# Edge sums from feature-major attributes, and 25 zero fills of 1 MB ahead of the loop

## The chip, the cores and the metric

The kernel runs on one core of one Trainium2 chip. The metric is device time in microseconds. A core has five engines that run programs of their own: PE (TensorE, matrix products and transposes), DVE (VectorE), ACT (ScalarE), POOL (GpSimd) and SP (SyncE, which here only issues DMAs). They share SBUF (128 partitions) and PSUM (8 banks here, each 128 x 512 float32) and wait for each other on semaphores. 16 DMA engines move data between memory and SBUF; SP, ACT and POOL issue the transfers.

## What is computed

50,000 nodes and 25,000 edges, each with 128 float32 features; the edges are sorted by their target `dst`, and `dst` is 50000 times the square of a uniform number, so low nodes have many edges. Layer 0 averages the attributes of the edges that arrive at a node and feeds a two-layer perceptron; layer 1 is an attention over edges. Each ends with a residual sum and a normalization.

```python
dst = minimum((50000 * uniform(25000) ** 2.0).astype(int32), 49999)     # then sorted
sums = segment_sum(edge_attr, dst, num_segments=50000)
counts = segment_sum(ones(25000), dst, num_segments=50000)
agg = sums / maximum(counts, 1.0)[:, None]
h = relu(concatenate([x, agg], axis=-1) @ W1 + b1)
x = layernorm(x + h @ W2 + b2)                                            # layer 0
...                                                                        # layer 1: q, k, v of x,
x = layernorm(x + attn_out @ out_w.T + out_b)                              # softmax by target
```

## The kernel before

Edges go in 49 groups of 512 (EG; padded to 25,088), nodes in 98 groups of 512 (NG). A table in memory (`table_scratch`, 50,000 x 128 float32) holds first the edge means by node and later layer 0's result.

**Setup.** SP loads the edge targets, the identity and the attributes of groups 0 to 3. DVE works out from the targets a mask (1 where an edge has the target of the edge before it), the reciprocals of the counts and the indices. The masks (`same_scratch`, L275) and the reciprocals (`rcount_scratch`, L279) go out to memory, and come back as rows (`mask_load`, L285) and as columns (L291). Then SP stores the bias parts (L304), which DVE makes (L725 to L729), and loads eight weights (L313). ACT issues seven small loads and then zero fills of the table, 49 in all, of 0.5 MB each: 13 ahead of its loop (L494 to L498, from `zeros`, a tile of 512 columns that is read twice in each fill, so that a row of a transfer is 2 KB), the others inside it (L509), three for each four groups.

**Edge sums** (49 groups). SP loads a group's attributes edge by edge (`attr_load`, L268: 128 x 4 rows of 512 B), four groups ahead. PE transposes them into PSUM (L969) and spreads the mask row over all partitions with a matmul (L972); ACT copies the mask to SBUF as bfloat16 (L513); DVE runs a scan, sum = mask * sum + attribute, along the edges (L742); PE transposes the sums back (L980); DVE scales two of the four tiles with the reciprocals (L748) and ACT the other two (L519) into `rows`, which holds all groups. The last edge of each target then has the mean. POOL scatters the rows of a group into the table with four indirect DMAs (L410), once the fills that they need are counted in `zeroed`. The order is written out by hand: `steps` runs a body with a lag between stages, with a hardware loop unrolled by 8 in the middle.

**Node loop** (98 groups). SP loads means (`an`, `mean_load`, L361) and `x` (L370) up to four groups ahead, after the waits for scattered groups and fills; group 3's load waits for all scans too, since the bfloat16 mask lies in a slot of `an`. PE transposes (L999) and multiplies (L1013, L1024), the others normalize, SP stores `x1` into the table (L382) and `o2` into the output (L393). Before `mean_load(0)` SP issues eight loads for layer 1 (`layer1_loads`, L333 and L336, groups 0 to 3). PE enters the loop after all means, the weights and the split of w1 by DVE (L756, L758).

**Edge loop** (49 groups). POOL gathers rows of the table, PE, DVE and ACT do the attention with scans of the same kind (L845, L923, L928), POOL scatters into the output.

## Time and profile before

| | us |
|---|---|
| median of 3 runs | 1322.15 |
| lowest and highest | 1320.78, 1326.81 |
| span of the profiled execution (first to last instruction) | 1316.5 |
| first scan of the edge sums starts | 33.25 |
| last scan of the edge sums ends | 136.58 |
| first transpose of the node loop | 140.16 |

Busy in the profiled execution: PE 1081.6 us, DVE 1081.2, ACT 917.1, POOL 818.0. The profile is one execution; its own time by the clock of the runs isn't known, only its span, which lies 5.65 us under the median of the runs. A time like "fill issue 1.34" is how long the issuing engine was held by one DMA issue; "landing" is from the start of the issue to the last byte. Spans of PE carry modelled ends.

### The profile page before, as it was taken

How to read it: one execution, taken by the hardware profiler on the slowest of the kernel's cores; microseconds unless marked ns; L12 is line 12 of the kernel's file. 1: busy time of each engine (PE TensorE's matmuls, PEld its weight loads, DVE VectorE, ACT ScalarE, POOL GpSimd, SP SyncE). 2: the span in 40 equal slices, each digit the busy share in tenths (PEclk: the TensorE clock that was granted, in tenths of full speed). 3: DMA queues.
4: the chain of work that ended last, by engine and by line, in shares of the span. 5: the costliest groups of instructions: out<-in, count | busy, mean ns of one | idle time of the engine just before them, and what ended most of it. 6: DMA issues, size and time to landing. Idle time of an engine off the chain costs nothing. (4 is left out here: it accounts for less than half of the span.)

```text
span 1316.5 us, 26379 instructions
## 1 busy us (share of the span) xinstructions
PE 1081.6 (82%) x5888; PEld 788.1 (60%) x5888; DVE 1081.2 (82%) x3658; ACT 917.1 (70%) x2055; POOL 818.0 (62%) x792
## 2 busy tenths in 40 slices
PE   1787899999999999999999188877777777777762
PEld 0555688888888888888888145544444444444442
DVE  3888488998989898898989379999888878887882
ACT  0555478898988889898889455676646665666582
POOL 0677777777777741221212664777777777777776
PEclk9888899999999999999999598999989998999885
DMA  7999567767777776665655321112111212222111
GB/s 264 342 328 330 179 180 219 223 213 230 221 230 230 229 216 184 196 190 186 197 184 176 110 51 43 36 45 46 50 52 51 56 53 55 55 56 56 49 41 36
DMA packets 145073, 193.89 MB, mean 147 GB/s; under 512 B 36459, under 2 KB 70744, under 8 KB 145018
## 3 DMA queue, kind: packets, MB, share of 16 engines
q1 hardware_dynamic: 105998, 123.63, 30.7%
q0 software_dynamic: 25088, 43.70, 12.0%
q10 hardware_dynamic: 13932, 26.02, 5.6%
q14 instruction: 43, 0.35, 0.1%
q8 instruction: 12, 0.20, 0.1%
HBM read 97.82 MB, written 102.96 MB: 153 GB/s over the span
## 5 line engine op out<-in xcount | busy, mean ns | idle before, releaser
L417 POOL DMA_INDIRECT rows<-table_scratch,gather_i x196 | 197.2, 1006 | 250.2 <-SPq L386 192.6
L417 POOL DMA_INDIRECT attr_sb<-table_scratch,src_idx x196 | 209.3, 1068 | 78.7 <-issue 74.7
L410 POOL DMA_INDIRECT out<-an,out_idx x196 | 216.3, 1104 | 64.7 <-issue 61.3
L410 POOL DMA_INDIRECT table_scratch<-rows,scatter_i x196 | 194.4, 992 | 97.1 <-issue 50.6
L1024 PE MATMUL bank<-w_sb,hT 128*128 128x128 f32 x1568 | 201.1, 281 | 0.0
L1024 PEld LDWEIGHTS bank<-w_sb,hT 128*128 128x128 f32 x1568 | 182.4, 191 | 22.2 <-issue 22.2
L550 ACT ACTIVATE o<-o,nb,rs 128x128 f32<-128x128 f32 x392 | 160.8, 487 | 0.0
L601 ACT ACTIVATE xT<-bank 128x512 f32<-128x512 f32 x49 | 29.3, 597 | 164.5 <-PE bank L1046 164.5
L565 ACT ACTIVATE hT<-bank,b_sb 128x512 f32<-128x512 f32 x196 | 122.4, 676 | 5.4 <-PE bank L1013 5.4
L557 ACT ACTIVATE x<-x,nb,rs 128x128 f32<-128x128 f32 x294 | 123.0, 486 | 2.6 <-DVE nb L779 2.6
L534 ACT ACTIVATE x_hi<-bank 128x512 fp32r<-128x512 f32 x98 | 58.6, 598 | 69.0 <-PE bank L999 69.0
L1043 PE MATMUL bank<-ident,attr_sb 128*128 128x128 f32 x196 | 32.9, 293 | 84.0 <-DMA attr_sb<-table_scratch,src_idx 84.0
L1043 PEld LDWEIGHTS bank<-ident,attr_sb 128*128 128x128 f32 x196 | 23.0, 146 | 119.8 <-DMA attr_sb<-table_scratch,src_idx 91.6
L1013 PE MATMUL bank<-x_hi,w_hi 128*128 128x512 f32 x196 | 85.1, 434 | 0.0
L794 DVE BATCH_NORM_STATS2 st<-x 128x6 f32<-128x128 f32 x392 | 84.7, 278 | 0.0
L813 DVE BATCH_NORM_STATS2 st<-o 128x6 f32<-128x128 f32 x392 | 82.2, 272 | 0.3
L593 ACT ACTIVATE an<-xn,nb,rs 128x128 f32<-128x128 f32 x196 | 80.2, 489 | 0.4 <-DVE nb L873 0.4
L894 DVE TENSOR_TENSOR xn<-bank,rows 128x512 f32<-128x512 f32 x49 | 33.9, 691 | 55.5 <-PE bank L1073 55.5
L1013 PE MATMUL bank<-a_hi,w_hi 128*128 128x512 f32 x196 | 77.1, 393 | 0.0
L1013 PE MATMUL bank<-x_hi,w_lo 128*128 128x512 f32 x196 | 76.9, 392 | 0.0
L742 DVE TENSOR_TENSOR_SCAN sumT<-an,sumT,bank 128x512 f32<-128x512 bf16 x48 | 61.3, 1277 | 18.5 <-ACT an L513 16.9
L776 DVE TENSOR_TENSOR x_lo<-bank,x_hi 128x512 fp32r<-128x512 f32 x98 | 67.6, 690 | 10.8 <-ACT x_hi L534 10.7
(157 smaller groups left out, 2868.2 us busy)
## 6 DMA issues: line engine op xcount, KB each, us to landing
table_scratch<-zeros ACTq DMA_DIRECT2D x49, 512.0 KB, 6.8
an<-table_scratch SPq DMA_DIRECT2D x98, 256.0 KB
xn<-x SPq DMA_DIRECT2D x98, 256.0 KB
table_scratch<-x SPq DMA_DIRECT2D x98, 256.0 KB
out<-o SPq DMA_DIRECT2D x98, 256.0 KB
attr_sb<-attr SPq DMA_DIRECT2D x48, 256.0 KB
reset_sb<-reset_scratch SPq DMA_DIRECT2D x49, 128.0 KB, 3.0
table_scratch<-rows,scatter_i POOLq DMA_INDIRECT x196
```

The source lines that it names most:

```text
L410: pool.indirect_dma_start(out=target, out_offset=bass.IndirectOffsetOnAxis(ap=index[:, j:j + 1], axis=0), in_=source(j), in_offset=None, b ...
L417: pool.indirect_dma_start(out=target(j), out_offset=None, in_=source, in_offset=bass.IndirectOffsetOnAxis(ap=index[:, j:j + 1], axis=0), b ...
L550: i = nc.scalar.activation(o2[:, m, j, :], o2[:, m, j, :], ACT.Identity, bias=nb2[:, m, j:j + 1], scale=rs2[:, m, j:j + 1])
L557: i = nc.scalar.activation(x1[:, m, j, :], x1[:, m, j, :], ACT.Identity, bias=nb1[:, m, j:j + 1], scale=rs1[:, m, j:j + 1])
L565: i = nc.scalar.activation(hT[:, m % 2, c, :], banks[2 + 2 * (m % 2) + c][:, :], ACT.Relu, bias=b1_sb[:, c:c + 1])
L593: i = nc.scalar.activation(o3[:, m, j, :], z3[:, m, j, :], ACT.Identity, bias=nb3[:, m, j:j + 1], scale=rs3[:, m, j:j + 1])
L742: V.tensor_tensor_scan(sumT[:, k, :], same_sb[:, k % 2, :], banks[k % 2][:, :], start, ALU.mult, ALU.add).then_inc(s["a_scan"], 1)
L776: V.tensor_tensor(x_lo[:, k % 2, :], banks[0][:, :], x_hi[:, k % 2, :], ALU.subtract)
L794: i = V.bn_stats(st1[:, kz % 2, j, :], x1[:, kz, j, :])
L813: i = V.bn_stats(st2[:, kr % 2, j, :], o2[:, kr, j, :])
L1013: i = T.matmul(bank[:, :], left, right[:, m % 2, :], start=(n == 0), stop=(n == 5))
L1024: i = T.matmul(bank[:, j * P:(j + 1) * P], hT[:, m % 2, c, j * P:(j + 1) * P], w2_sb[:, c, :], start=False, stop=(c == 1 and j == TILES - 1))
```

## The change

The attributes arrive already transposed: the host side lays them out as 49 groups of 128 features x 512 edges, padded with zeros. `attr_load` brings a group straight to the scan's layout (128 rows of 2 KB), for all 49 groups, and waits for the scan of four groups back instead of the transposes. PE's transposes L969, the tail tile, ACT's mask copy and DVE's scalings go; the scan reads the mask from PSUM (float32) and the attributes from SBUF; ACT scales all four tiles. The reciprocals are copied from PSUM by ACT instead of DVE, behind the fills.

The table's zero fills become 25 of up to 1 MB (the last 0.43 MB), from a tile of 2048 columns that borrows `mx`, 8 KB a row of a transfer. ACT issues all of them in a row ahead of its loop and waits for none. They count in three semaphores by region (fills 0 and 1, 2 to 9, 10 to 24); POOL's scatters wait for region 0 and, by the group's last target, for the others; `mean_load` waits for the regions it reads. DVE waits for all and refills `mx` before the edge loop.

The bias parts are made by POOL instead of DVE, and `layer1_loads` of groups 0 to 3 move from before `mean_load(0)` to node group 12. The wait of `mean_load` for all scans goes.

```diff
-ZROWS = -(-NODES // (EG * P))
+ZROWS = 16
 ZSTEP = P * ZROWS
+ZNUM = -(-NODES // ZSTEP)
+ZREGIONS = (0, 2, 10, ZNUM)
...
+        def region_zeroed(r):
+            return 16 * (ZREGIONS[r + 1] - ZREGIONS[r]) + (1 if r else 0)
...
             def attr_load(g, k):
-                wait(sp, s["a_T"], g - 3)
+                wait(sp, s["a_scan"], g - 3)
                 stand(sp, "gate_sp")
-                sp.dma_start(attr_sb[:, k, :, :],
-                             attr[bass.ds(g * GROUP, GROUP), :].rearrange("(j p) f -> p j f", p=P))\
+                sp.dma_start(attr_sb[:, k, :], attrT[bass.ds(g, 1), :, :].rearrange("g p e -> (g p) e"))\
                     .then_inc(attr_in[k], 16)
...
             def mask_load(g, k):
-                wait(sp, s["a_T"], g - 3)
+                wait(sp, s["a_same"], g - 3)
...
-            for g in range(4):
-                layer1_loads(g, g)
-
             sp.wait_ge(s["needs_made"], 1)
...
-                sp.wait_ge(s["zeroed"], node_zeros(g, k))
-                if isinstance(g, int) and g == 3:
-                    sp.wait_ge(s["a_scan"], EG)
+                if isinstance(g, int):
+                    for r in range(len(zero_out)):
+                        if last_fill(node_base(g) + GROUP) > ZREGIONS[r]:
+                            sp.wait_ge(zero_out[r], region_zeroed(r))
+                else:
+                    for r in range(len(zero_out)):
+                        sp.wait_ge(zero_out[r], region_zeroed(r))
...
             def node_io(g, k, _=None):
+                if isinstance(g, int) and g == 12:
+                    for q in range(4):
+                        layer1_loads(q, q)
...
                     pool.wait_ge(s["a_mean"], g + 1)
-                    pool.wait_ge(s["a_mean_act"], g + 1)
-
-                    pool.wait_ge(s["zeroed"], pool.value_load(need_zeroed[:, g:g + 1], min_val=1, max_val=EG))
+                    pool.wait_ge(zero_out[0], region_zeroed(0))
+                    fills = [pool.value_load(need_zeroed[r - 1][:, g:g + 1], min_val=1, max_val=region_zeroed(r))
+                             for r in (1, 2)]
+                    pool.wait_ge(zero_out[1], fills[0])
+                    stand(pool, "gate")
+                    pool.wait_ge(zero_out[2], fills[1])
...
             act.wait_ge(s["zeros_set"], 1)
-            act.wait_ge(s["rows_in"], 32)
...
+            def zero_fill(z):
+                region = sum(z >= first for first in ZREGIONS[1:])
+                base = z * ZSTEP
+                if base + ZSTEP <= NODES:
+                    act.dma_start(table_d[base:base + ZSTEP, :].rearrange("(p r) f -> p (r f)", p=P), zeros)\
+                        .then_inc(zero_out[region], 16)
...
+            for z in range(ZNUM):
+                zero_fill(z)
+            act.wait_ge(s["setup_t"], 5)
+            for b in range(2):
+                nc.scalar.activation(rcount_t[:, b * (ET // 2):(b + 1) * (ET // 2)],
+                                     banks[6][:, b * P:b * P + ET // 2], ACT.Copy).then_inc(s["rcount_set"], 1)
...
-                    for j in range(TILES // 2, TILES):
+                    for j in range(TILES):
                         i = nc.scalar.activation(rows[:, bass.ds(h, 1), j, :].rearrange("p g f -> p (g f)"),
-                                                 banks[6 + m % 2][:, j * P:(j + 1) * P], ACT.Copy,
+                                                 banks[2 + m % 2][:, j * P:(j + 1) * P], ACT.Copy,
                                                  scale=rcount_t[:, bass.ds(h * TILES + j, 1)])
...
             def sums(g, k, _=None):
+                dve.wait_ge(s["a_same"], g + 1)
+                dve.wait_ge(attr_in[k], slot_count(g, k, 16))
+                wait(dve, s["a_back"], g - 3)
+                wait(dve, s["a_scan"], g)
+                start = 0.0 if isinstance(g, int) and g == 0 else sumT[:, (k - 1) % 4, GROUP - 1:GROUP]
+                V.tensor_tensor_scan(sumT[:, k, :], banks[4 + k % 2][:, :], attr_sb[:, k, :], start,
+                                     ALU.mult, ALU.add).then_inc(s["a_scan"], 1)
...
             steps(dve, NG, 6, node_dve)
 
+            for r in range(len(zero_out)):
+                dve.wait_ge(zero_out[r], region_zeroed(r))
+            V.memset(mx[:, 0, 0:1], -FAR).then_inc(s["e_carry"], 1)
...
             def edge_sums(g, k, _=None):
                 if inside(g, EG):
...
                     wait(pe, s["a_scan"], g - 1)
-                    for j in range(TILES):
-                        src = attr_tail[:, j, :] if last else attr_sb[:, k, j, :]
-                        T.transpose(banks[k % 2][:, j * P:(j + 1) * P], src, ident[:, :])
-
                     pe.wait_ge(same_in[k], slot_count(g, k, 16))
                     T.matmul(banks[4 + k % 2][:, :], ones3[0:1, :], same_row[:, k, :], start=True, stop=True)\
-                        .then_inc(s["a_T"], 1)
+                        .then_inc(s["a_same"], 1)
```

## Rows read from the trace of the kernel before

**Rows 1.** The page, busy time of each engine over the span.
```profile
PE 1081.6 (82%) x5888; PEld 788.1 (60%) x5888; DVE 1081.2 (82%) x3658; ACT 917.1 (70%) x2055; POOL 818.0 (62%) x792
```

**Rows 2.** Busy time by stretch: PE, PEld, DVE, ACT, POOL, granted clock, DMA share, GB/s.
```profile
22.00:28.00 6.00, 0.76 (x3) 0.10 (x1) 0.00 (x0) 0.00 (x0) 0.00 (x0) 1.00 1.07 400
...
50.00:70.00 20.00, 15.34 (x81) 10.44 (x79) 15.43 (x27) 11.24 (x28) 15.13 (x17) 0.83 1.02 321
70.00:90.00 20.00, 17.32 (x83) 12.02 (x84) 16.18 (x30) 10.21 (x26) 15.41 (x16) 0.74 1.02 328
...
200.00:250.00 50.00, 50.00 (x318) 41.57 (x317) 44.97 (x213) 45.08 (x111) 38.43 (x39) 1.00 0.72 220
```

**Rows 3.** Timeline from the start: start, length, instruction, count, idle before and releaser.
```profile
0.91 0.48 DVE L670 MEMSET zeros<- 128x512 f32 x1 [0.91 <-PEq L1116]
...
3.88 27.36 ACTq L491 DMA_DIRECT2D table_scratch<-zeros  x13
...
24.09 1.62 SPq L313 DMA_DIRECT2D b_sb<-b  x1
...
31.32 1.28 ACT L513 ACT_TABLE_LOAD   x1 [31.32 <-issue]
...
33.25 1.22 DVE L742 TENSOR_TENSOR_SCAN sumT<-an,bank 128x512 f32<-128x512 bf16 x1 [13.58 <-ACT an L513]
...
34.58 1.28 DVE L742 TENSOR_TENSOR_SCAN sumT<-an,sumT,bank 128x512 f32<-128x512 bf16 x1
...
36.43 0.60 PE L972 MATMUL bank<-xd,ones 1*128 1x512 bf16 x1
...
36.96 1.11 PE L980 MATMUL bank<-ident,sumT 128*128 128x128 f32 x4
...
39.16 1.12 POOL L410 DMA_INDIRECT table_scratch<-rows,scatter_i  x1 [37.66 <-ACT rows L519]
```

**Rows 4.** The zero fills' issues between 18 and 36 us, and their landing.
```profile
L491 ACTq DMA_DIRECT2D table_scratch<-zeros x12: 542/1341/1722, 18.5 to 35.7; - x12
...
DMA to landing us min/median/max: 3.9/6.7/7.6
```

**Rows 5.** DMA issues: count, KB of each, us from issue to landing.
```profile
hT<-dst_row SPq DMA_DIRECT2D x1, 98.0 KB, 2.5
...
b_sb<-b SPq DMA_DIRECT2D x1, 1.0 KB, 6.7
```

**Rows 6.** Groups of instructions between 32 and 138 us: busy, mean ns, idle before.
```profile
L410 POOL DMA_INDIRECT table_scratch<-rows,scatter_i x78 | 76.0, 974 | 61.1 <-ACT rows L519 38.6 <-issue 18.9 <-DVE rows L748 1.5
L742 DVE TENSOR_TENSOR_SCAN sumT<-an,sumT,bank 128x512 f32<-128x512 bf16 x48 | 61.3, 1277 | 18.5 <-ACT an L513 16.9 <-issue 0.7 <-PE bank L980 0.6
...
L519 ACT ACTIVATE rows<-bank,rcount_t 128x128 f32 (+1 forms) x98 | 30.6, 364 | 26.8 <-PE bank L980 26.4
```

**Rows 7.** Timeline of the edge sums between 60 and 70 us.
```profile
61.72 0.66 PE L980 MATMUL bank<-ident,sumT 128*128 128x128 f32 x4 [1.01 <-DVE sumT L742]
...
67.50 0.38 SPq L268 DMA_DIRECT2D attr_sb<-attr  x1
...
68.12 0.36 SPq L285 DMA_DIRECT2D xd<-same_scratch  x1
...
69.03 0.38 SPq L268 DMA_DIRECT2D attr_sb<-attr  x1
```

**Rows 8.** Timeline from the end of the edge sums to the node loop.
```profile
134.44 0.65 SPq L370 DMA_DIRECT2D xn<-x  x1
...
135.30 1.28 DVE L742 TENSOR_TENSOR_SCAN sumT<-an,sumT,bank 128x512 f32<-128x512 bf16 x1
...
140.16 1.09 PE L999 MATMUL bank<-ident,xn 128*128 128x128 f32 x4 [2.87 <-DMA xn<-x]
```

**Rows 9.** The chain that ended last, a scan of the edge loop with float32 operands.
```profile
1262.67 1.26 DVE sumT L928
```

More of the change, by code:

```diff
@@ L193, in build @@
         attr_in = [sem(f"attr_in{k}") for k in range(4)]
-        zero_out = [sem(f"zero_out{k}") for k in range(ZFILLS)]
+        zero_out = [sem(f"zero_out{k}") for k in range(len(ZREGIONS) - 1)]
         dst_in = [sem(f"dst_in{k}") for k in range(4)]
@@ L486, in _ @@
             act.wait_ge(s["zeros_set"], 1)
-            act.wait_ge(s["rows_in"], 32)
-            def zero_fill(z, done):
-                base = min(z * ZSTEP, NODES - ZSTEP) if isinstance(z, int) else z * ZSTEP
-                act.dma_start(table_d[bass.ds(base, ZSTEP), :].rearrange("(p a b) f -> p a (b f)", p=P, b=4),
-                              zeros[:, :].unsqueeze(1).to_broadcast((P, ZROWS // 4, 4 * P))).then_inc(done, 16)
-            for z in range(3):
-                zero_fill(z, s["zero_first"])
@@ L496, in _ @@
-            act.wait_ge(s["rcount_in"], 16)
-            for z in (*range(3, ZFIRST), EG - 1):
-                zero_fill(z, s["zero_first"])
-            act.wait_ge(s["setup_c"], 7)
-            def mean_act(g, k, q):
-                if isinstance(g, int) and g == 3:
-                    act.wait_ge(s["zero_first"], 16 * (ZFIRST + 1))
-                    act.sem_inc(s["zeroed"], ZFIRST)
-                if 1 <= k <= ZFILLS and (not isinstance(g, int) or g < EG):
-                    if not isinstance(g, int) or g >= 4:
-                        act.wait_ge(zero_out[k - 1], slot_count(g, k, 16, 1))
-                        act.sem_inc(s["zeroed"], 1)
-                    zero_fill(q * ZFILLS + k - 1 + ZFIRST, zero_out[k - 1])
-                if inside(g, EG):
-                    act.wait_ge(s["a_T"], g + 1)
-                    wait(act, s["a_scan"], g - 1)
-                    nc.scalar.activation(same_sb[:, k % 2, :], banks[4 + k % 2][:, :], ACT.Copy)\
-                        .then_inc(s["a_same"], 1)
+            def zero_fill(z):
[4 more added lines that the diff above has]
+                        .then_inc(zero_out[region], 16)
+                else:
+                    act.dma_start(table_d[base:NODES, :].rearrange("(p r) f -> p r f", p=ZTAIL),
+                                  zeros[0:ZTAIL, 0:P].unsqueeze(1).to_broadcast((ZTAIL, (NODES - base) // ZTAIL, P)))\
+                        .then_inc(zero_out[region], 16)
@@ L656, in _ @@
             V = nc.vector
-            done = [0, 0]
+            done = [0]
             def then(ins):
@@ L719, in _ @@
             then(V.tensor_scalar(base_c, base_f, last_f, None, ALU.is_le, ALU.add, accum_out=needs[0:EG, 1:2]))
-            then(V.tensor_scalar(zbase_c, zbase_f, last_f, None, ALU.is_le, ALU.add, accum_out=needs[0:EG, 2:3]))
+            for r in (1, 2):
+                then(V.tensor_scalar(needs[0:EG, 1 + r:2 + r], last_f, float(ZREGIONS[r] * ZSTEP),
+                                     float(region_zeroed(r)), ALU.is_ge, ALU.mult))
             dve.wait_ge(s["setup_t"], 3)
-            V.tensor_scalar(needs_i[:, :], banks[7][0:1, 0:3 * P], 1.0, None, ALU.max).then_inc(s["needs_made"], 1)
@@ L755, in _ @@
+            steps(dve, EG, 0, sums)
             dve.wait_ge(s["weights_in"], 16 * 8)
@@ L951, in _ @@
             pe.wait_ge(s["setup_v"], 29)
-            for c in range(3):
+            for c in range(4):
                 i = T.transpose(banks[7][0:1, c * P:(c + 1) * P], needs[:, c:c + 1], ident[:, :])
```

119 lines of the change are left out of this document (39 added, 80 removed).

## The prediction, made before the kernel was changed

> **What bounds the kernel now.** I read the page's busy shares first, then the busy time by stretch (which stage is full of what), the timeline of the setup with its DMA issues (what the first scan waits for), and the groups of instructions of the edge sums. In the node loop from 147 us on PE is busy all the time (50.00 of 50 us), so that loop lasts as long as PE's instructions last and ends as much earlier as it starts earlier [rows 1, 2]. The change leaves it alone, and the edge loop behind it too. What can move is the time of the first node transpose, 140.16 us [rows 8].
>
> Before that stand setup and edge sums. The first scan runs at 33.25 us, and DVE stood idle for 13.58 us before it, waiting for ACT's copy of the mask, while ACT did nothing for 31.3 us but issue DMAs, 27.36 us of them the first 13 zero fills and the waits between them [rows 3]. Then 49 groups go by until the last scan ends at 136.58 us [rows 8], (136.58 - 33.25) / 49 = 2.11 us a group, with DVE doing a scan of 1.28 us and two scalings, ACT a mask copy and two scalings of 0.36, PE eight transposes and a matmul [rows 6]. The DMA engines are full all that time too (share 1.02, 321 and 328 GB/s in two stretches of it) [rows 2], so two limits lie close together.
>
> **The setup after the change.** Fills start at 3.88 us now, behind ACT's small issues; the memset of 2048 columns takes four times the 0.48 us of the one of 512, from 0.91 to 2.85, which those issues hide [rows 3]. So they start there again. What 25 fills in a row do, the stretch from 20 to 32 us shows in small. There a fill's issue takes 1.34 us in the median and up to 1.72 instead of 0.54, and it lands 6.7 us after its start (median, 7.6 at most) [rows 4]: ACT is held to the pace at which the engines drain, and 6.7 less its own issue is some four fills of 0.5 MB ahead of it. SP is held as well: its issue of a 1 KB load takes 1.62 us, about the time of a fill's, and that load lands 6.7 us after its start, like a fill, where 98 KB landed in 2.5 us before the flood [rows 3, 5]. So what SP asks for stands in line behind the fills.
>
> The Trainium skill (DMA: Bandwidth & Descriptors, section Queues, rings and completion order) speaks against that reading: each engine takes turns between the queues that have work, so SP's load would pass ACT's fills. By that rule the time would be that of the first rival below; the row of the 1 KB load disagrees with it.
>
> How the backlog grows with 1 MB fills in rows of 8 KB no row shows: in bytes it would stay at 2 MB, in number of rows (128 a fill instead of 256) reach 7 or 8 MB, in number of commands 4 MB. I take 4 MB, the middle, because about four fills and as many small SP transfers were out together; the other two are the ends.
>
> Bytes until the last fill has landed: 25.6 MB of fills, seven attribute loads of 0.26 (1.8 MB), 0.8 MB of weights, 0.6 MB of masks and indices: 28.8 MB. The flood moved 400 GB/s with rows of 2 KB and the small transfers [rows 2]; I take 405 for rows of 8 KB (ends 385 and 425). 28.8 / 0.405 = 71 us, so the last fill lands at 75 us (ends 72 and 79). A fill drains in 2.6 us. ACT gets free four fills earlier, at 65, loads its table (1.28 us [rows 3]), copies the reciprocals (two of some 0.4) and can scale from 67 us.
>
> SP in the meantime has 17 issues ahead of the load of group 4 (two mask stores, one of reciprocals, four mask rows, the reciprocals back, bias, eight weights), each now 2.6 us from about 6 us on: that load is issued at 50 and lands near 61, its mask near 63, group 5's near 69. Scans 0 to 3 are done by then, and DVE can't pass group 5 before ACT scales, as a scan waits for the transposes of three groups back and those for the scaling two groups back. When the flood ends at 75 us, about 6 of 49 scans are done.
>
> **The loop after the change.** Per group go: PE's four transposes of the attributes, ACT's mask copy, DVE's two scalings; ACT gets two more scalings. DVE: the scan alone; two scans with nothing between them started 1.33 us apart (33.25, 34.58) [rows 3]. A scan with its mask as float32 out of PSUM has no row; the edge loop's with both operands float32 takes 1.26 us, so I take no change (with 1.1 and 1.5 as ends) [rows 9]. ACT: four scalings of 0.36 us, overlapping, are under 1.45 [rows 6]. PE: four transposes take 0.66 us at the full level of the clock and 1.11 at the half one, the mask's matmul 0.60 there and some 0.36 at the full one [rows 3, 7]; the clock granted in the sums is 0.83 and 0.74 in two stretches, now one level (2.4 GHz), now the other (1.2) [rows 2]. On the half level transposes of group g-1 and the matmul of g+1 stand between two scans and make about 1.6 us a group. SP: load and mask row were issued 0.62 us apart, and 0.91 to the next load, 1.53 a group, a wait of SP's perhaps in it [rows 7]. DVE's 1.33 most of the time and 1.6 in a quarter of it: 1.40 us (ends 1.33 and 1.7). A load of 0.26 MB each 1.4 us and scatters of at most 0.064 MB each 1.27 us are under 240 GB/s, which the engines can once the fills are through.
>
> 43 groups x 1.40 = 60 us, so the last scan ends at 75 + 60.2 = 135.2 us against 136.58: 1.4 us earlier. That is all that is left of a loop that is 0.7 us a group shorter, because ACT's free time moves from 31 to 65 us and only 6 groups fit beside the fills.
>
> **Small edits.** From last scan to first node transpose it is 3.58 us now, the end of it a wait of 2.87 us for an xn load that was issued at 134.44, behind eight issues of layer-1 loads [rows 8]. Those go to node group 12, so the load comes early; left are four transposes and four scalings, 2.0 to 2.1 us: 1.5 us won. The eight issues cost SP some 5 us inside the node loop, where it waits for PE's pace three groups ahead; hidden (uncovered it would be a once-only 5 us). The bias chain on POOL hides behind the wait for means, and the refill of mx behind the loop's drain. Waiting for fills by region costs nothing here: all have landed by 75 us, before any node group is read. Scatters start at about 69 us instead of 39.16; 78 of them went out until 138 us, 1.27 us each, 5.1 for the four of a group [rows 3, 6]. Node group 3 needs eleven edge groups counted (targets are drawn as 50000 u squared and sorted, and rows up to 2048 hold a fifth of them), each counted two groups late: 13 x 5.1 = 66 us after the first, 135 us, and is due 15 us after the first node transpose, with 3 us for the load: so the node loop could start from 123 us on. That is late next, with 14 us to spare.
>
> Sum: -1.4 - 1.5 = -2.9 us on the span of 1316.5 (1313.6). The median lies 5.65 above that span; I keep the distance: **1319.3 us**.
>
> **Rivals.**
> 1. *SP's loads pass the fills, or the backlog counts rows.* For it: a fill of 8 KB rows has 128 of them instead of 256. Against: the 1 KB load [rows 3, 5]. ACT is free seven fills early, at 57, scales from 59, and is fed: 59 + 49 x 1.36 = 126, 10.6 earlier; with 1.5: 1310 us. If ACT weren't held at all, the loop would end between 105 and 123 by the bytes left, 1290 to 1307. Chance 0.25.
> 2. *Setup's small transfers stand behind nearly all fills* (slower). Masks and reciprocals each go out to memory and back, and a backlog of eight fills is 21 us a hop. It decides from where the first mask or the reciprocals land after the last fill: then no scan is done at 75 us, and the sums last 75 + 3 + 49 x 1.40 = 146.6 us, 10 later, with 1.5 back: 1331 us. If only group 4 lands after it, 45 groups are left: 138 us, 1322. Chance 0.17.
> 3. *An engine becomes the bound of the loop:* PE stays at the half level or SP's two issues a group stretch. 1.7 us a group gives 75 + 73 = 148 us and 1332 us. For it: SP's 1.53 now; against: PE has less work than now. Chance 0.13.
> 4. My forecast, 0.45, from 1312 (72 us and 1.33) to 1326 (79 us, 1.50, 43 left).
>
> A measurement of this kernel can tell about 0.5%, 6.6 us. Forecast: 0.09 faster, 0.34 same, 0.02 slower. Rival 1: 0.21 and 0.04. Rival 2: 0.06 same, 0.11 slower. Rival 3: 0.04 and 0.09. Together faster 0.30, same 0.48, slower 0.22. The range has to reach to rival 1 and just over rivals 2 and 3: 1305 to 1333.
>
> **What the new profile would show.** ACT's row of fills lasting to about 65 us with 2.6 us an issue (much shorter: rival 1); GB/s near 400 until 75; first scaling near 67; scans 0 to 3 early, then a gap until about 63, six done at 75 (none: rival 2); scans 1.33 to 1.6 apart afterwards (1.7: rival 3); the first node transpose near 137.3, about 2 us after the last scan; POOL's first scatter near 69 and no SP wait on it. I am wrong in the main if fills and loads don't share one line, or if the backlog isn't about four fills.

## The result: 1328.8 us where 1319.3 was forecast, and the profile after

| | before | after |
|---|---|---|
| median of 8 runs each | 1322.28 us | 1328.82 us (1326.27 to 1333.07) |
| after to before | | 1.0054 (1.0036 to 1.0071) |
| profiled execution, its span | 1316.5 us | 1327.4 us |
| last scan of the edge sums ends | 136.58 us | 141.69 us |
| first node transpose | 140.16 us | 144.10 us |
| last node transpose | 710.58 us | 719.12 us |
| edge loop, first transpose to last | 508.4 us | 511.0 us |

The change costs 6.5 us where 2.9 us were to be won. The two profiles lie further apart, by 10.9 us: 3.9 until the first node transpose, 4.6 more in the node loop, 2.4 in what follows, above all the edge loop. That loop isn't touched by the change and took 505.7 to 512.2 us in the profiles of all kernels below, so its share is taken here for spread of its own. Part of the 10.9 us is the kernel before: wherever a run's own time and the span of its profile are both known, the span lies 1.8 to 2.1 us below, so the profiled execution of before took about 1318.4 us (an estimate), 3.9 under its median, while after's (1329.27 us) lies near its own. I compare the kernels by the time of their first and last node transpose.

The page's busy times stand in the same order as in [rows 1]. DVE lost 24 us, PE gained 7, though it has 195 matmuls fewer on record:

```profile
PE 1088.9 (82%) x5693; PEld 783.0 (59%) x5693; DVE 1057.2 (80%) x3551; ACT 916.1 (69%) x2106; POOL 821.0 (62%) x796
```

The busy time by stretch, columns as in [rows 2]:

```profile
22.00:28.00 6.00, 0.00 (x0) 0.00 (x0) 0.00 (x0) 0.00 (x0) 0.00 (x0) 1.00 1.03 427
...
70.00:80.00 10.00, 6.33 (x20) 3.25 (x20) 4.21 (x4) 3.42 (x12) 7.56 (x9) 1.00 0.97 340
90.00:100.00 10.00, 9.95 (x32) 4.95 (x31) 8.27 (x7) 6.95 (x25) 7.66 (x8) 1.00 0.65 191
200.00:250.00 50.00, 47.43 (x288) 39.36 (x286) 40.39 (x195) 40.74 (x101) 38.42 (x39) 0.97 0.71 217
```

From 22 to 28 us nothing but the DMA engines works. From 90 to 100 PE is busy 9.95 of 10 us, while the DMA engines are at a share of 0.65: the sums are bound by PE. From 200 to 250, PE has 2.57 us without work, which it had not before.

The timeline of setup and sums (start, length, instruction, count, idle before and its releaser):

```profile
3.79 44.94 ACTq L489 DMA_DIRECT2D table_scratch<-mx  x24
...
30.52 1.23 DVE L710 TENSOR_TENSOR_SCAN sumT<-bank,attr_sb 128x512 f32<-128x512 f32 x1 [12.81 <-PE bank L928]
...
31.84 1.52 SPq L254 DMA_DIRECT2D attr_sb<-attrT  x1
...
48.76 2.27 ACTq L492 DMA_DIRECT2D table_scratch<-mx  x1
51.07 1.28 ACT L500 ACT_TABLE_LOAD   x1 [51.07 <-issue]
...
52.79 2.17 ACT L509 ACTIVATE rows<-bank,rcount_t 128x128 f32<-128x128 f32 x8
...
56.82 1.15 POOL L390 DMA_INDIRECT table_scratch<-rows,scatter_i  x1 [44.89 <-DMA table_scratch<-mx]
...
59.83 1.28 DVE L710 TENSOR_TENSOR_SCAN sumT<-bank,sumT,attr_sb 128x512 f32<-128x512 f32 x1 [23.48 <-PE bank L928]
```

Scans 0 to 3 run at 30.5 to 35.1 us, then DVE waits 23.48 us for scan 4, whose attributes were issued at 31.84 and whose mask came last. ACT is free at 51.0 instead of 65 us. The fills' issues and their landing, then the one fill issued just before SP's loads of weights and its landing, and two of these loads (count, KB of each, us from issue to landing):

```profile
L489 ACTq DMA_DIRECT2D table_scratch<-mx x24: 381/2218/4287, 3.8 to 46.6; - x24
DMA to landing us min/median/max: 9.1/28.2/32.7
...
L489 ACTq DMA_DIRECT2D table_scratch<-mx x1: 4287/4287/4287, 20.6 to 20.6; - x1
...
DMA to landing us min/median/max: 29.6/29.6/29.6
...
prob<-w SPq DMA_DIRECT2D x1, 256.0 KB, 13.2
...
qkvw_sb<-qkv_wT SPq DMA_DIRECT2D x1, 192.0 KB, 21.9
```

A fill lands 28.2 us after its issue (median): at a drain of 2.5 us each, eleven are outstanding, not four. SP's loads don't stand behind those eleven. The first of the weights (`prob`) is issued at 21.4 us, 0.8 us after a fill, and lands at 34.6, while that fill lands at 50.2. The seven behind it, all issued by 27.6 us, land one by one at 39.5, 42.1, 45.1, 47.7, 50.2, 52.7 and 55.6 us, each within 0.2 us of a fill's landing. What the engines moved between 34 and 56 us says why (queue, packets, MB, share of the 16 engines' time; the upper line is the queue of ACT's fills, the lower one SP's):

```profile
q10 hardware_dynamic: 1181, 8.60, 92.6%
q1 hardware_dynamic: 1184, 0.65, 9.7%
```

The packets are as good as equal in number, and very unequal in size: on average 7.3 KB of a fill and 0.55 KB of SP's. The engines take turns between the two queues, packet by packet. So a load of 128 rows takes about as long as a fill of 128 rows, however few bytes it has, and what it waits for is what SP itself has asked for before it. The attributes of group 4 went out behind eight loads of weights, the last of which landed at 55.6 us; that is the wait in front of scan 4.

The steady state after the flood:

```profile
82.02 0.60 PE L928 MATMUL bank<-xd,ones 1*128 1x512 bf16 x1
...
82.56 1.11 PE L935 MATMUL bank<-ident,sumT 128*128 128x128 f32 x4
...
83.61 0.60 PE L928 MATMUL bank<-xd,ones 1*128 1x512 bf16 x1
...
140.41 1.28 DVE L710 TENSOR_TENSOR_SCAN sumT<-bank,sumT,attr_sb 128x512 f32<-128x512 f32 x1 [0.30 <-PE bank L928]
...
144.10 1.12 PE L952 MATMUL bank<-ident,xn 128*128 128x128 f32 x4 [1.23 <-ACT rows L509]
```

Mask matmul 0.60 us, four transposes 1.11, one behind the other: 1.60 us from group to group. Both lengths are those of the half level of the clock [rows 3], at which the kernel before starts its sums too; from 38 us on before's four transposes take 0.66 us most of the time. And the place in the node loop where PE stood still, with SP's issues ahead of it:

```profile
205.23 0.60 SPq L308 DMA_DIRECT2D src_idx<-src_i  x1
...
209.94 0.55 SPq L311 DMA_DIRECT2D reset_sb<-reset_scratch  x1
...
210.60 0.36 SPq L349 DMA_DIRECT2D xn<-x  x1
...
215.32 0.66 PE L952 MATMUL bank<-ident,xn 128*128 128x128 f32 x4 [2.57 <-DMA xn<-x]
```

Layer-1 loads are issued from 205.23 to 210.5, the load of xn that PE needs next goes out at 210.60, and PE waits for it until 215.32. Node group 12 starts 8.64 us and group 13 7.58 us after the one before, instead of 5.91: 4.4 us in all.

### The profile page after: what moved, and what is told of

Its sections match the earlier page's. It is cut to its first block and busy times, and to the rows that moved or that the text cites. A ratio compares the mean times of both kernels' runs of the same rounds, so it can differ in the third digit from the quotient of the medians.

```text
span 1327.4 us, 25989 instructions
## 1 busy us (share of the span) xinstructions
PE 1088.9 (82%) x5693; PEld 783.0 (59%) x5693; DVE 1057.2 (80%) x3551; ACT 916.1 (69%) x2106; POOL 821.0 (62%) x796
## 5 line engine op out<-in xcount | busy, mean ns | idle before, releaser
L710 DVE TENSOR_TENSOR_SCAN sumT<-bank,sumT,attr_sb 128x512 f32<-128x512 f32 x48 | 61.6, 1283 | 48.4 <-PE bank L928 46.2
L509 ACT ACTIVATE rows<-bank,rcount_t 128x128 f32 (+1 forms) x196 | 55.8, 368 | 35.5 <-PE bank L935 35.5
## 6 DMA issues: line engine op xcount, KB each, us to landing
table_scratch<-mx ACTq DMA_DIRECT2D x24, 1024.0 KB, 28.2
```

The lines of the kernel that those rows point to most:

```text
L710: V.tensor_tensor_scan(sumT[:, k, :], banks[4 + k % 2][:, :], attr_sb[:, k, :], start, ALU.mult, ALU.add).then_inc(s["a_scan"], 1)
```

## The experiments

"First node transpose" and "last scan" are read from the profile of each kernel; ratios are to the kernel before, run in the same sessions (medians 1320.38, 1320.27 and 1322.02 us there).

### 1. Layer-1 loads back at the start of the sums

```diff
+            for g in range(4):
+                layer1_loads(g, g)
             sp.wait_ge(s["needs_made"], 1)
...
-                if isinstance(g, int) and g == 12:
-                    for q in range(4):
-                        layer1_loads(q, q)
```

> The changed kernel with the eight layer-1 loads of groups 0 to 3 issued ahead of mean_load(0) again instead of at node group 12. Theory (SP is late at node group 12): node groups 12 and 13 are 5.91 us apart again instead of 8.64 and 7.58, 4.4 us less; the first node transpose comes up to 2 us later; 1325 to 1326 us against 1328.8. Rival (the node loop loses these 4.4 us anyway, by a late scatter or by the clock): the gap stays, 1329 us or more.

1326.39 us, ratio 1.0042 (1.0022 to 1.0061). The last scan ends at 141.66, as in after, but the first node transpose is late again, waiting for its load:

```profile
146.70 1.09 PE L952 MATMUL bank<-ident,xn 128*128 128x128 f32 x4 [3.87 <-DMA xn<-x]
```

That is 2.6 us later than in after. In exchange the loop has no gap at group 12, and the last node transpose comes at 718.2 us instead of 719.1. So moving these issues wins 2.6 us in one place and loses 4.4 in the other (1.0 of which comes back at node group 2, which is that much later here). The loss in the node loop is caused by them. The medians, 1326.39 and 1328.82 us, are too close to show it; it is the traces that do.

### 2. The same loads at node group 5

```diff
-                if isinstance(g, int) and g == 12:
+                if isinstance(g, int) and g == 5:
```

There SP has no results to store yet, and so more time between its loads.

> The changed kernel with the eight layer-1 loads issued at node group 5 instead of 12. In the kernel before SP issues nothing between 142.3 and 157.5 us, ahead of its step 5, where it waits for the first results of the node loop, while in the steady loop an xn load goes out only 3.9 us before its transposes. Theory (eight issues of 5.4 us cost the loop what SP has no idle time for): no gap at groups 11 to 13, 4.2 to 4.4 us less and nothing lost at the start: 1328.8 - 4.4, 1324 us. Rival (their 0.5 MB cost the same wherever they are moved in the loop): a gap of about 4 us at groups 4 to 6, 1328 us.

1323.02 us, ratio 1.0015 (0.9994 to 1.0035). The busy time by stretch shows the node loop without its gap, and the issues stand early:

```profile
161.92 0.59 SPq L308 DMA_DIRECT2D src_idx<-src_i  x1
...
166.28 0.53 SPq L311 DMA_DIRECT2D reset_sb<-reset_scratch  x1
...
200.00:250.00 50.00, 50.00 (x320) 42.02 (x319) 44.65 (x217) 44.47 (x110) 38.40 (x39) 1.00 0.73 225
```

Last scan 141.89, first node transpose 144.3, last 715.0: 4.1 us earlier than after, and the time fell by 5.8 (of which the edge loop's own spread may hold a part). The eight issues stood between the loads of node groups 4 and 5, and not in the long idle stretch that the expectation names, which ends at 156.32 us with the load of group 4. In after's trace SP had nothing to issue there from 161.87 to 166.31 us:

```profile
161.54 0.33 SPq L337 DMA_DIRECT2D an<-table_scratch  x1
...
166.31 0.33 SPq L349 DMA_DIRECT2D xn<-x  x1
```

At group 12 that pause is 3.4 us (issues end at 205.13, the next load would have been due at 208.53), against 5.4 us of issues. So some two thirds of the change's loss of 6.5 us are this one placing, and with both ends of the move right the change is no different from before by what can be measured.

### 3. Fills in a row in the kernel before, and nothing else

```diff
-            for z in range(3):
-                zero_fill(z, s["zero_first"])
-            act.wait_ge(s["rcount_in"], 16)
-            for z in (*range(3, ZFIRST), EG - 1):
-                zero_fill(z, s["zero_first"])
+            for z in range(EG):
+                zero_fill(z, s["zeroed"] if z < 4 else s["zero_first"])
...
-                    zero_fill(q * ZFILLS + k - 1 + ZFIRST, zero_out[k - 1])
```

POOL and SP wait for the first four fills, and from edge group 14 and node group 8 on for all; the last fill covers the rest of the table.

> The kernel before with only the order of its fills changed: all 49 fills of 0.5 MB in a row ahead of ACT's loop (the last one shorter), waited for by their first four and by the rest. Theory (the row costs, the feature-major layout gains): ACT is held until about 72 us, the first scan follows at 74 instead of 33, 49 groups at 1.9 to 2.1 us, last scan at 168 to 177 us against 136.6, 1352 to 1361 us. So the layout is worth what lies between this and the changed kernel. Rival (fills in a row are hidden behind the setup anyway): within 5 us of 1322.

1340.22 us, ratio 1.0163 (1.0137 to 1.019). ACT can't copy the first mask until its row of fills is out, so DVE's first scan waits 49.49 us:

```profile
73.44 1.22 DVE L736 TENSOR_TENSOR_SCAN sumT<-an,bank 128x512 f32<-128x512 bf16 x1 [49.49 <-ACT an L511]
...
100.00:120.00 20.00, 16.21 (x103) 10.51 (x101) 19.37 (x34) 13.19 (x35) 15.12 (x17) 1.00 0.60 168
...
L966 PE MATMUL bank<-xd,ones 1*128 1x512 bf16 x12 | 4.6, 385 | 0.0
```

The last scan ends at 160.4 and the first node transpose runs at 163.1. Groups then come 1.74 to 1.78 us apart, faster than I expected, and faster than the 2.11 of before: DVE is busy 19.37 of 20 us, and its scan and two scalings set the pace. So part of the 2.11 in before was the fills in and beside the loop, or the half level of the clock, to which before fell for stretches of its sums (0.66 from 50 to 60 us) and this kernel did not; the two aren't told apart. The last line, of the same stretch, has the mask's matmul at 385 ns on average: with eight transposes a group, PE is at its full level here, and came to it by itself: four transposes took 1.11 us at 79.59 and 0.66 at 81.66. The row costs this kernel 20 us, and the rest of the change gives 11 to 14 back (1340.2 to 1328.8, or 1.0163 to 1.0054): the mask from PSUM lets scans 0 to 3 run before ACT is free, and takes DVE's two scalings off.

### 4. Fills paced instead of in a row

```diff
-            for z in range(ZNUM):
-                zero_fill(z)
+            send(3)
+            act.wait_ge(s["rcount_in"], 16)
+            send(5)
...
             def mean_act(g, k, q):
...
+                send(5 + int(g * 0.33))
...
             def node_act(g, k, q):
...
+                if isinstance(g, int) and g < 12:
+                    send(sent[0] + 1)
```

`send(n)` issues fills until n are out; the loop of ACT is written out, so that each group can differ.

> The changed kernel with the same 25 fills spread: 3 at the start, 2 behind the reciprocals' load, then one by ACT after each three edge groups, the last four in the node loop. Theory (the row of fills holds ACT, and SP's loads stand behind it): the first scan near 25 us, no gap between scans 3 and 4, 49 groups at the 1.60 us of the changed kernel's last 30, the last scan ends near 104 us instead of 141.7, 1328.8 - 37 = about 1291 us. Rival (the engines' bytes bound the stage in any order): the last scan ends near 125 or later, 1312 us or more. Rival (mean_load's scatters are late next): first node transpose not before first scatter + 52 us, which is some 80 us and doesn't bind.

1305.98 us, ratio 0.9885 (0.9847 to 0.9924): 22.8 us below the change as it was made. First scan at 23.04, scan 4 at 32.91 instead of 59.83, last scan end 115.68, first node transpose 118.09. A fill lands in 10.8 us. Now the groups are 1.84 us apart, and what is late is the load of attributes:

```profile
60.00:80.00 20.00, 17.45 (x55) 8.85 (x55) 13.95 (x12) 12.54 (x44) 15.13 (x17) 1.00 0.98 351
...
112.99 2.70 DVE L722 TENSOR_TENSOR_SCAN sumT<-bank,sumT,attr_sb 128x512 f32<-128x512 f32 x2 [1.31 <-DMA attr_sb<-attrT]
```

So the row of fills, not the new sums, is what keeps the change from paying: while it drains, the sums stand nearly still.

### 5. Is PE at the half level because it works too little?

```diff
+                    for j in range(2):
+                        T.transpose(banks[0][:, j * P:(j + 1) * P], ident[:, :], ident[:, :])
                 h, m = g - 1, (k - 1) % 4
```

Two idle transposes a group behind the mask's matmul, into a bank that nobody reads.

> The changed kernel with two idle transposes of the identity into an unused bank added on PE in each edge group. Theory (1.60 us a group is PE at its half clock level, because PE has too little work there to be raised): PE is raised, four transposes take 0.66 us instead of 1.11, scans come 1.35 us apart, 38 groups x 0.25 = 9 us less: 1320 us. Rival (PE isn't raised, whatever the work): two more transposes of 0.28 us at the half level make 2.1 us a group, 38 x 0.5 = 19 us more: 1348 us.

1330.37 us, ratio 1.0078 (1.0052 to 1.0105). The profile is of the slowest of its six executions, 1342.16 us; the other five took 1327.84 to 1332.44. In the profiled one the level did not rise:

```profile
100.96 0.60 PE L928 MATMUL bank<-xd,ones 1*128 1x512 bf16 x1
...
101.49 0.69 PE L931 MATMUL bank<-ident 128*128 128x128 f32 x2
...
101.97 1.06 PE L937 MATMUL bank<-ident,sumT 128*128 128x128 f32 x4
...
100.00:120.00 20.00, 20.00 (x71) 12.33 (x70) 12.95 (x11) 11.34 (x41) 15.43 (x16) 1.00 0.56 162
```

PE is busy 20.00 of 20 us and still at the half level; groups are 2.00 us apart and the last scan ends at 157.06. The extra 0.40 us a group is what the two transposes take. That shows that PE bounds the sums: in this execution work added to PE alone moves their end by 15.4 us, near 38 groups x 0.40, and the span by 12.9. The other five were 10 to 14 us shorter than this one. Whether the level rose in them no trace shows, so "six transposes a group don't raise it" holds for one execution.

### 6. A burst as well

```diff
+                    for j in range(32 if isinstance(g, int) and g == 7 else 0):
+                        T.transpose(banks[1][:, j % 4 * P:(j % 4 + 1) * P], ident[:, :], ident[:, :])
+                    for j in range(2):
+                        T.transpose(banks[0][:, j * P:(j + 1) * P], ident[:, :], ident[:, :])
```

> The changed kernel with two idle transposes a group as in the run before, and with 32 more of them in one go at edge group 7. Theory (PE stays at its half level because its work there is broken up, and keeps the full level once a dense stretch has raised it): behind the burst four transposes take 0.66 us and scans come 1.35 us apart to the end. Rival (two extra transposes a group aren't enough to keep it, or it isn't the clock): transposes stay at 1.11 us or fall back to it within some groups, scans 2.0 us apart as in the run without a burst.

One run: 1321.71 us. From about 76 us on PE is at its full level, and stays there:

```profile
101.64 0.39 PE L928 MATMUL bank<-xd,ones 1*128 1x512 bf16 x1
101.96 0.44 PE L933 MATMUL bank<-ident 128*128 128x128 f32 x2
102.37 0.66 PE L939 MATMUL bank<-ident,sumT 128*128 128x128 f32 x4
...
80.00:100.00 20.00, 18.97 (x102) 10.24 (x102) 18.25 (x15) 16.28 (x58) 15.24 (x16) 1.00 0.70 194
```

The groups are 1.41 us apart, DVE is the busiest but for PE (18.25 of 20 us), the last scan ends at 136.09 and the first node transpose runs at 138.04. These are near the 1.40 us and the 135.2 and 137.3 us of the prediction, reached only because the level was forced up. So the pitch of 1.60 is that of the clock. It also shows that six transposes a group hold the level once it is up. Whether the change's own four would, no run tried. For the time as a whole this is a single execution, 7.1 us below after's median.

### 7. What the line of outstanding fills counts

```diff
-                    act.dma_start(table_d[base:base + ZSTEP, :].rearrange("(p r) f -> p (r f)", p=P), zeros)\
+                    act.dma_start(table_d[base:base + ZSTEP, :].rearrange("(p a b) f -> p a (b f)", p=P, b=4),
+                                  zeros[:, 0:4 * P].unsqueeze(1).to_broadcast((P, ZROWS // 4, 4 * P)))\
```

The same 1 MB, as 512 rows of 2 KB instead of 128 of 8 KB.

> The changed kernel with the same 25 fills of 1 MB in a row, but each of them 512 rows of 2 KB instead of 128 of 8 KB (source read four times). If the line in front of a transfer counts rows, it shrinks to a quarter of the bytes: fills land some 7 us after issue instead of 28, ACT is held until about 75 us instead of 51, small loads land 7 us after issue; fewer groups are done at 81 us: about 6 instead of 11, last scan 5 x 1.6 = 8 us later, 1337 us. If it counts commands or bytes: landing 28 us and ACT free at 51 us as before, 1329 us; the rate of the flood 400 GB/s instead of 421 in either case, which adds 4 us.

1334.08 us, ratio 1.0107 (1.0074 to 1.014).

```profile
L489 ACTq DMA_DIRECT2D table_scratch<-mx x24: 661/2582/4511, 3.8 to 65.1; - x24
DMA to landing us min/median/max: 9.4/13.4/17.7
...
20.00:40.00 20.00, 4.78 (x14) 2.04 (x14) 5.07 (x4) 0.00 (x0) 0.00 (x0) 1.00 1.06 401
```

13.4 us to landing, so about 5.3 fills outstanding instead of eleven, and ACT held until 70 us. Rows matter to how deep ACT's own line is, then, but not alone: four times the rows, and half the fills. By rows the line would have held 2.8 fills, by commands eleven. Fills of 0.5 MB in 2 KB rows stood seven to eight deep in experiment 3 (8.5 to 10 us to landing). No single count fits all three, and what ACT's line counts stays open. SP's weights landed 6.9 to 8.4 us after issue, not 13.2 to 28.0. That is what turns by packet give: between 24 and 30 us the two queues moved 958 and 954 packets, but those of the fills have 2 KB now, and a load waits less for each of its own. Scan 4 came at 74.94 and the last scan ended at 149.83, 8.1 us later than after, with the same pitch of 1.598. Here scan 4 waited for PE and PE for ACT's first scaling (45.16 us, until 73.27): short rows bring the loads sooner, but ACT is held longer, and the sums need both.

### 8. Toward a better version: fewer bytes beside the sums

Since loads share the engines with fills, I moved half of the paced fills into the node loop, where the DMA engines have room (share 0.72 [rows 2]), and spread the layer-1 loads.

```diff
+            send(3)
+            act.wait_ge(s["rcount_in"], 16)
+            send(4)
...
+                send(4 + int(g * 0.19))
...
-                if isinstance(g, int) and g == 12:
-                    for q in range(4):
-                        layer1_loads(q, q)
+                if isinstance(g, int) and 12 <= g < 16:
+                    layer1_loads(g - 12, g - 12)
```

> Fills spread further than in the first paced run: 3 at the start, 1 behind the reciprocals' load, 9 in the edge sums, 12 in the first 12 node groups, where the DMA engines have 200 GB/s to spare; the layer-1 loads of groups 0 to 3 two by two at node groups 12 to 15 instead of eight at group 12. Theory (engines' bytes bounded the first paced run's sums, PE's 1.60 us a group is the next limit; SP was late by eight issues in a row): sums end near 104 us instead of 115.7, no gap at node group 12 (4.2 us), 1306 - 12 - 4 = 1290 us. Rival (loads are late because they stand behind single fills of 1 MB, not for lack of rate): sums end near 113 us, 1299 us.

1301.78 us, ratio 0.9863 (0.9833 to 0.9893). Last scan end 111.45, but the pitch is 1.85 us, although the engines now have room:

```profile
60.00:80.00 20.00, 17.88 (x56) 8.94 (x55) 14.50 (x12) 12.78 (x45) 15.43 (x16) 1.00 0.84 272
```

The engines aren't full at a share of 0.84, but PE still waits for masks (1.80 us of idle time before the mask's matmul at 97.11, 1.25 before the one at 107.97). I read it so that a load beside a single fill of 1 MB comes some 2.5 us later than the buffers allow; smaller fills test that in experiment 10. Node groups 11, 12 and 13 started 7.30, 7.62 and 9.63 us after the one before: the layer-1 loads again, or the fills that are in this loop now (experiment 12).

### 9. The same with PE warmed

36 idle transposes ahead of the sums and two a group.

```diff
+            for j in range(36):
+                T.transpose(banks[0][:, j % 4 * P:(j % 4 + 1) * P], ident[:, :], ident[:, :])
...
+                    for j in range(2):
+                        T.transpose(banks[0][:, j * P:(j + 1) * P], ident[:, :], ident[:, :])
```

> The same as the paced2 kernel, with 36 idle transposes on PE ahead of the edge sums, while it waits for the masks, and two in each group. Theory (a dense stretch raises PE and the rest keeps it up): transposes 0.66 us from the first group, scans 1.35 to 1.45 us apart, sums end near 92 us, 1278 us. Rival (PE falls back to the half level): 2.0 us a group, sums end near 125 us, 1311 us.

1306.6 us, ratio 0.9916 (0.9884 to 0.9949), so 4.8 us worse. The first scan runs at 26.51 us, 5.0 later than without the 36 transposes, which stand ahead of the first mask on PE.

```profile
40.00:60.00 20.00, 18.70 (x69) 11.71 (x69) 12.45 (x10) 10.29 (x36) 15.24 (x16) 0.51 0.74 247
```

The level was up at 23 us and groups 1.41 us apart until 38 us. Then a load was late, PE waited, and the level was at the half again (granted clock 0.51 from 40 to 60). It rose once more, for part of the time from 60 to 80, and fell again; at the half level the idle transposes only cost. In this kernel the full level held only as long as no load was late.

### 10. Fills of 0.5 MB, half of them in the node loop

```diff
-ZROWS = 16
+ZROWS = 8
...
-ZREGIONS = (0, 2, 10, ZNUM)
+ZREGIONS = (0, 4, 20, ZNUM)
...
+            send(4)
+            act.wait_ge(s["rcount_in"], 16)
+            send(6)
...
+                send(6 + int(g * 0.41))
...
+                if isinstance(g, int) and g < 12:
+                    send(sent[0] + 2)
```

49 fills of 0.5 MB in rows of 4 KB; 26 are out by the end of the sums, the others two a node group; layer-1 loads at node group 5.

> Fills of 0.5 MB (49 of them, rows of 4 KB), 26 of them up to the end of the edge sums, spread over the groups, 23 in the first 12 node groups, layer-1 loads at node group 5. Theory (a load of attributes has some 4.8 us from its slot's release to its scan, and a 1 MB fill in front takes 2.5 of them, a 0.5 MB fill 1.25): no scan waits for its load, 1.60 us a group instead of 1.85, last scan ends at 23 + 78 = 101 us instead of 111.5, no gap at group 12 (6.8 us in the paced2 run): 1301.8 - 10 - 6 = 1286 us. Rival (the line's length in bytes counts, whatever the pieces): 1.85 us a group, 111 us, 1296 us by the gap alone.

1293.21 us, ratio 0.9782 (0.974 to 0.9823), the best of all, 35.6 us below the change as made and about 29 below before.

```profile
L489 ACTq DMA_DIRECT2D table_scratch<-mx x48: 338/339/1923, 3.8 to 167.4; - x48
DMA to landing us min/median/max: 8.1/9.3/9.8
...
40.00:60.00 20.00, 19.95 (x63) 10.06 (x63) 15.76 (x13) 14.37 (x51) 15.12 (x17) 1.00 0.96 322
```

First scan 19.81, last scan end 100.89, pitch 1.64 with PE busy 19.95 of 20 us: PE at the half level bounds the sums again, and no longer the loads. What did it, the smaller fill or its shorter row (4 KB instead of 8), isn't told apart; as the engines take turns by packet, it may well be the row. The node loop pays some of it back (groups 5, 11 and 13 came after 7.84, 7.61 and 8.52 us instead of 5.91).

### 11. The same, warmed

The edit of experiment 9 on that kernel.

> The same with 36 idle transposes ahead of the edge sums and two in each group. Theory (PE falls back to the half level where a late load leaves it idle, which small fills avoid): it stays at the full level, 1.41 us a group as behind the burst of the warmburst run, last scan ends near 95 us, 1280 us. Rival (it falls back in spite of it): 2.0 us a group, last scan near 122 us, 1306 us.

1303.88 us, ratio 0.9862 (0.982 to 0.9903): 10.7 us worse, 4.5 of them by a later first scan (24.34). The level went up and down (granted clock 0.74, 0.56, 0.85 in successive stretches), pitch 1.76, last scan 108.09. The idle work costs more than the level gives here too.

### 12. The same, all fills by the end of the sums

```diff
-            send(4)
+            send(6)
...
-            send(6)
+            send(10)
...
-                send(6 + int(g * 0.41))
+                send(10 + int(g * 0.8))
```

> Fills of 0.5 MB as in the small kernel, but all 49 of them up to the end of the edge sums. Theory (bytes bound it): 25.6 + 12.8 + 1.5 + 4 MB at 421 GB/s are 104 us from 4 us on, last scan ends at 108 to 112 us, 1293 to 1297 us, some 8 more than with 23 of them in the node loop. Rival (fills in the node loop cost there what they save here): no slower than the small kernel.

1300.66 us, ratio 0.9841 (0.9798 to 0.9883).

```profile
80.00:100.00 20.00, 16.84 (x53) 8.33 (x51) 13.10 (x11) 11.40 (x40) 15.43 (x16) 1.00 1.02 385
```

At a share of 1.02 the sums are bound by bytes: pitch 1.96, last scan 116.77, later than I expected. Half of the fills in the node loop is worth 16 us at the end of the sums, of which 7.5 are left in the time. The node loop shows where the rest went: from first to last transpose it takes 570.8 us here and 578.2 with the fills in it, both with the layer-1 loads at group 5. Groups 11 and 13 have no gap here, so those gaps in experiment 10 are the fills'.

## Why the prediction was wrong, step by step

**Fills and loads share one line: wrong.** The two queues took turns, with 1181 packets of fills to 1184 of SP's loads between 34 and 56 us, and a load issued 0.8 us after a fill landed 15.6 us before it. The Trainium skill (DMA: Bandwidth & Descriptors, section Queues, rings and completion order) has each engine take turns between the queues that have work; the trace agrees. The row that the prediction held against it, a 1 KB load with a fill's 6.7 us [rows 5], couldn't tell: in that stretch SP and ACT issued one for one (fills at 22.4 and 24.0 us, the load at 24.1), so a line and turns give the same time. That scan 4 came at 59.83 us, near the 63 or so of the prediction, is luck of the mechanism: the load waited behind SP's own weights, a packet for a packet, not behind ACT's fills. No run tried the loads of attributes ahead of the weights.

**Four fills outstanding: wrong, eleven.** ACT was free at 51.0 us, not 65, its first scaling ran at 52.79, not 67, and POOL's first scatter at 56.82, not 69. Rival 1 had both halves of what happened, loads that pass the fills and ACT free early, and priced them at 10.6 us won; nothing of the kind was won, since turns by packet fed ACT one group in 3.8 to 4.0 us as long as fills were left. The rival's step from "ACT is free" to "and is fed" is what failed there.

**Last fill landed at 75 us: 80.9.** The rate was well sized (421 GB/s in the full stretches, 405 taken, but only 267 from 4 to 10 us), but 14 attribute loads shared the flood instead of seven, and the queues moved 31.1 MB by 81 us instead of 28.8 by 75. That is 5.9 us later, and it bought groups done in the meantime:

**Groups done when the flood ends: 11, not 6.** Load 4 was issued at 31.84, not 50, since until 25 us SP's issues took 0.3 to 0.9 us each and not 2.6, and its scan came at 59.83. From there four scans came 3.8 to 4.0 us apart, and the next ones closer. Five groups fewer to come, -7.0 us at 1.40.

**The pitch of 1.40 us: the step that failed.** It was 1.60 for 37 intervals. The prediction had the number ("about 1.6 at half level") and gave it a quarter of the time, on the granted clock of 0.83 and 0.74 in [rows 2]. But that clock was that of another load: before has eight transposes and a matmul a group, the change leaves four and a matmul. Experiment 3, with before's load on PE, comes to the full level and keeps it, and the change has the half one throughout its sums, in each of the four profiles that have its four transposes behind the row of fills (after, experiments 1, 2 and 7). So with the work that it took off PE the change lost the rise to the full level; that work is all that differs on PE between the two, but by which measure of it the level rises, no run shows. 38 groups at 0.20 more are 7.6 us, and the sum closes: 135.2 + 5.9 - 7.0 + 7.6 = 141.7, measured 141.69. Experiment 6 with its 1.41 us, two transposes more and not less, shows that the clock is the cause of the 1.60, experiment 5 that PE is what the sums wait for. Rival 3 was this mechanism, with 1.7 us; its argument against, "PE has less work than now", was the reason for it.

**From last scan to node transpose, 2.1 us: 2.41** (four transposes at the half level, 1.11 us instead of 0.66), so 1.2 won of the 1.5.

**Eight issues hidden in the node loop: wrong, 4.4 us**, the "once-only 5 us" that stood in the brackets. SP was not three groups ahead. In before's trace the load of xn goes out 3.9 us before its transposes:

```profile
299.11 0.35 SPq L370 DMA_DIRECT2D xn<-x  x1
...
303.02 0.60 PE L999 MATMUL bank<-ident,xn 128*128 128x128 f32 x4
```

So an issue row of over 5 us can't hide there. Between the loads of node groups 4 and 5, where SP pauses for 4.4 us, it can: in experiment 2 the load of group 5 went out 0.6 us later than in after, that group came 6.22 us after the one before instead of 5.91, and the gap of 4.4 us was gone.

**Scan with its mask as float32 from PSUM: right**, 1.28 us. **Scatters and regions not binding: right**, no wait of SP on a scatter at the start of the node loop. **Rival 2** (no scan before the end of the flood) did not come.

**From 1319.3 to 1328.8 us:** the first node transpose came 6.8 us later than forecast (144.10 for 137.3; 6.5 of it the last scan), the node loop took 4.6 us more, what follows 2.4 more. The distance of 5.65 us from span to median, which the forecast kept, held some 3.9 us by which before's profiled execution was a quick one; after's distance is 1.4, which takes 4.2 us off. The sum is 9.6, measured 9.5. The steps that failed are the pitch and the hidden issues: without their 7.6 and 4.4 us the change would, by this sum, have won some 5 us instead of losing 6.5.

What the prediction never weighed is the price of the row itself. It took it as given that 1.4 us are "all that is left"; experiments 3 and 4 put 20 to 23 us on it.

## What to carry to other kernels

When a change takes work from TensorE in a light loop, price the rest at the lower level of its clock until a row shows the upper one at that load, and add nothing for warmth unless nothing else there is ever late. Large background writes take turns with the loads beside them, and where that goes packet by packet, writes in long rows take most of the time from loads in short ones, and a load waits for all that its own engine asked for before: send the writes in small pieces at the pace of the work, a part of them into a stage that has room, and look for a stretch where the issuing engine truly idles before moving a row of issues there. How far ahead a queue runs is read from the distance between the issue of a load and its first use, not from the number of buffers.

## What the runs showed that was not expected

- The granted clock stands at 1.00 before PE was first raised, though its instructions take the half level's time (four transposes 1.11, matmul 0.60 us). After's sums read 1.00 throughout at half level; the node loop's dense work raised it at 151 us, where in before it rose at 38 us, within the sums. The column is to be believed only from its first change on; until then read the length of a known instruction. The Trainium skill (TensorE: Matmul & The Clock Gate, section Part 1: The HAM clock gate (the "warmup" mystery)) says the slow level is the state at rest and activity lifts it; the trace agrees. PE's busy share is no guide to it: 20.00 of 20 us in experiment 5's profile, and not raised before the node loop.
- Beside ACT's fills a load of SP's takes a fill's time whatever its bytes: the last seven weights, 192 KB down to 1 KB in 128 rows each, landed 2.5 to 2.9 us apart (the first of these 4.9 us behind `prob`), with fills landing 2.5 to 2.9 us apart beside them.
- Rows of 8 KB moved 421 GB/s, rows of 2 KB 401 to 409. That 3 to 5% was worth less than short pieces: the same bytes in fills of 0.5 MB and rows of 4 KB instead of 1 MB and 8 KB (and the layer-1 loads earlier) took the time from 1301.8 to 1293.2 us.
